# x @ B, one inner final, the sums and the g transposes gathered at the end of a unit, and more zero matmuls with a smaller first piece of A at the start

## The diff under test

At the start the first piece of A is one of eight blocks (it was two), and three more matmuls of zeros stand behind the four that were there. Only two finals lie within units, behind units 5 and 6, so fourteen stand behind unit 7. The seven products of a unit stand in a row, but for x times B, which in units 3 and 4 comes ahead of P4 and in units 5 and 6 behind it. The sums and logits of a duo come at the end of the unit of its x times B, the route in the unit after that, the transposes at that unit's end. ScalarE's exponential comes behind the copy U4 instead of U2. The x loads of a unit stand behind the fourth quarter's (R21), but for the first one.

```diff
-A_FIRST = 2
+A_FIRST = 1
+WARM_UP = 3
...
-    window_final = {(5, "end"): 0, (6, "mid"): 1, (6, "end"): 2, (7, "mid"): 3, (7, "end"): 4}
+    window_final = {5: 0, 6: 1}
...
-    def sums_duo(u):
+    def route_duo(u):
         return duo(u - ROUTE_FROM - 1)
 
-    def g_duo(u):
-        return duo(u - ROUTE_FROM - 2)
...
-                if BxT_duo(u) is not None:
+                if u == ROUTE_FROM:
                     load_x(BxT_duo(u))
                 load_W(u, R21)
                 if BxT_duo(u) is not None:
-                    load_x(BxT_duo(u) + 1)
+                    for b in range(BxT_duo(u) + (u == ROUTE_FROM), BxT_duo(u) + DUO):
+                        load_x(b)
...
# ScalarE
             for u in range(FIRST_FAST, UNITS):
                 copy_chain(u, "P1")
-                early = 4 if (u, "mid") in window_final else 2
-                some_rows(u - 1, 0, early)
-                if g_duo(u) is not None:
-                    copy_GT(g_duo(u))
-                store_final(u - 1, "end")
+                some_rows(u - 1, 0, 2)
                 copy_chain(u, "U2")
-                some_rows(u - 1, early, early + 1)
-                if sums_duo(u) is not None:
-                    exps(sums_duo(u))
+                some_rows(u - 1, 2, 3)
                 copy_chain(u, "P7")
-                some_rows(u - 1, early + 1, early + 2)
+                some_rows(u - 1, 3, 4)
                 copy_chain(u, "U4")
-                some_rows(u - 1, early + 2, 6)
+                if route_duo(u) is not None:
+                    exps(route_duo(u))
+                some_rows(u - 1, 4, 6)
                 if BxT_duo(u) is not None:
                     copy_BxT(BxT_duo(u))
-                store_final(u, "mid")
                 some_rows(u - 1, 6, 8)
+                if route_duo(u) is not None and u < LAST:
+                    copy_GT(route_duo(u))
+                if u in window_final:
+                    act.wait_ge(F_added, 2 * window_final[u] + 2)
+                    store(act, window_final[u])
+            copy_last_rows(act, nc.scalar.copy, rows_copied, rows_at(LAST - 1), 0, 0)
             copy_GT(LAST_DUO)
-            copy_last_rows(act, nc.scalar.copy, rows_copied, rows_at(LAST - 1), 0, 0)
-            store_final(LAST, "end")
             copy_last_rows(act, nc.scalar.copy, rows_copied, rows_at(LAST - 1), 1, 0)
...
# VectorE
                 sum_T4(u)
                 if u == ROUTE_FROM:
                     slot_table()
-                add_window(u, "mid")
-                if sums_duo(u) is not None:
-                    route(sums_duo(u))
+                if route_duo(u) is not None:
+                    route(route_duo(u))
                 parts_C22_C12(u)
                 if u < LAST:
                     sum_T1(u + 1)
-                add_window(u, "end")
-                if u < LAST:
                     part_C21(u)
+                if u in window_final:
+                    add(window_final[u])
...
# TensorE
             for acc in plain_banks[0]:
                 nc.tensor.matmul(acc[:, N:], zeros[:, 0:P], zeros, start=True, stop=True)
+            for _ in range(WARM_UP):
+                nc.tensor.matmul(ps_F[0][:, 0:P], zeros[:, 0:P], zeros[:, 0:P], start=True, stop=True)
...
             for half in range(2):
                 pe.wait_ge(W_first[half], DMA)
                 first_k(half)
+            pe.wait_ge(A_landed[1], DMA)
             here(0, R11)
             for ah in range(2):
                 plain_k(0, 0, 1, ah)
-            pe.wait_ge(A_landed[1], DMA)
...
                 product_P2(u)
-                if sums_duo(u) is not None:
-                    sums_and_logits(sums_duo(u))
-                if g_duo(u) is not None:
-                    g_transposes(g_duo(u))
-                window(u, "mid")
                 product_P6(u)
                 product_P7(u)
                 product_P5(u)
+
+                if BxT_duo(u) is not None and u not in window_final:
+                    BxT_product(BxT_duo(u))
+                product_P4(u)
+                if u in window_final:
+                    BxT_product(BxT_duo(u))
+                    final(window_final[u])
                 if BxT_duo(u) is not None:
-                    BxT_product(BxT_duo(u))
-                window(u, "end")
-                if u == LAST:
-                    g_transposes(LAST_DUO)
-                product_P4(u)
+                    sums_and_logits(BxT_duo(u))
+                if route_duo(u) is not None:
+                    g_transposes(route_duo(u))
             for f in OUTSIDE:
                 final(f)
```

More of the change, by code:

```diff
@@ L127, in BxT_duo @@
         return duo(u - ROUTE_FROM)
-    def sums_duo(u):
+    def route_duo(u):
         return duo(u - ROUTE_FROM - 1)
-    def g_duo(u):
-        return duo(u - ROUTE_FROM - 2)
     LAST_DUO = NB - DUO
-    assert g_duo(LAST) == LAST_DUO - DUO
+    assert route_duo(LAST) == LAST_DUO
     with ExitStack() as ctx:
@@ L463, in copy_GT @@
                 nc.scalar.copy(GT[:, b:b + DUO, :].rearrange("p b s -> p (b s)"), ps_B[:]).then_inc(GT_copied, DUO)
[L465 to L469, removed]
             some_rows(0, 0, 8)
@@ L606, in add @@
                     nc.vector.tensor_tensor(v, v, final_banks[f][j][:], ALU.add).then_inc(F_added, 1)
-            def add_window(u, window):
-                if (u, window) in window_final:
-                    add(window_final[u, window])
             def W_of(u, q):
@@ L875, in AG_spread @@
                                  AG_own[:].rearrange("p a e -> p (a e)"), start=True, stop=True).then_inc(spread_done, 1)
-            def window(u, name):
-                if (u, name) in window_final:
-                    final(window_final[u, name])
             pe.wait_ge(A_landed[0], DMA)
```

## The computation

```python
Bx = jnp.einsum('bni,bri->bnr', x, B[adapter_ids])
y = jnp.einsum('bnr,bor->bno', Bx, A[adapter_ids])          # SCALING is 1
gate_logits = jnp.einsum('bsh,he->bse', y, gate_w)
top_vals, top_idx = jax.lax.top_k(gate_logits, 2)
probs = jax.nn.softmax(top_vals, axis=-1)
w_e = jnp.einsum('bsk,bske->bse', probs, jax.nn.one_hot(top_idx, 8))
out = x + jnp.einsum('bseo,bse->bso', jnp.einsum('bsh,eho->bseo', y, expert_w), w_e)
```

## The kernel as it stood

| what | value |
|---|---|
| time, median of three runs | 156.71 us (156.46 to 158.13) |
| profiled execution: time, span of the trace | 157.09 us, 155.4 us |
| TensorE busy | 148.0 us (95%) |
| VectorE, ScalarE, GpSimd busy | 108.2, 78.1, 25.0 us |
| TensorE's waits, first: products' first operand (A) | 1.7 us |
| TensorE's waits: quarters of W, in two waits of P2 | 0.6 us |
| first product starts, last matmul ends | 5.06 us, 150.81 us |
| DMA moved | 51.73 MB, near 420 GB/s from 10 to 105 us |

### Its profile

One profiled execution on the slowest core, in us unless ns is written; L12 is line 12 of the kernel. 1 busy time (PEld: TensorE's weight loads), 2 busy tenths in 40 slices (PEclk: granted clock), 3 DMA queues, 4 the chain that ended last, 5 costly groups with the idle time before them and its releaser, 6 DMA issues.

```text
span 155.4 us, 2963 instructions
## 1 busy us (share of the span) xinstructions
PE 148.0 (95%) x1134; PEld 91.1 (59%) x1134; DVE 108.2 (70%) x213; ACT 78.1 (50%) x101; POOL 25.0 (16%) x47
## 2 busy tenths in 40 slices
PE   5699999999999999989999999999999999999990
PEld 3433333435666665656565656676666767888880
DVE  4022030063977997599969997799959999998781
ACT  0000029930669869566957695397524879910000
POOL 4000000000008000006000810074010301234310
PEclk9999999999999999999999999999999999999999
DMA  4999999999999999999999999998410303378767
GB/s 109 376 430 424 420 409 422 422 416 395 413 384 342 424 428 422 424 413 420 418 426 411 422 422 416 422 420 293 197 79 2 139 0 135 135 287 336 319 277 270
DMA packets 9661, 51.73 MB, mean 333 GB/s; under 512 B 1328, under 2 KB 1840, under 8 KB 4784
## 3 DMA queue, kind: packets, MB, share of 16 engines
q1 hardware_dynamic: 8496, 48.47, 76.5%
q10 hardware_dynamic: 1152, 3.08, 5.2%
HBM read 43.16 MB, written 8.39 MB: 332 GB/s over the span
## 4 chain that ended last, share of the span: by engine, by line
PE 83%; DMA 9%; DVE 4%; issue 1%; DVEq 0%; SPq 0%
PE ps_X L716 16%; PE ps_W L716 12%; PE ps_F L852 8%; DMA W_sb<-W_dram 6%; PE ps_Y L716 6%; PE ps_Z L716 6%; PE ps_Z L724 6%; PE ps_W L724 5%; PE ps_X L724 4%; PE ps_Y L724 4%; PE ps_B L807 4%; DVE W_sb L619 3%; DMA A_T<-A_dram 3%; PE ps_X L852 2%; PE ps_B L852 2%; PE ps_W L852 2%
## 5 line engine op out<-in xcount | busy, mean ns | idle before, releaser
L619 DVE TENSOR_TENSOR W_sb<-W_sb 128x2048 f32<-128x2048 f32 x24 | 55.0, 2292 | 9.7 <-PE ps_Z L716 5.4
L431 ACT COPY M_sb<-C_sb 32x1024 f32<-32x1024 f32 x28 | 29.2, 1043 | 0.5
L435 ACT COPY M_sb<-C_sb 16x1024 f32<-16x1024 f32 x28 | 29.2, 1043 | 0.5
L716 PE MATMUL ps_X<-W_sb,S 128*64 128x256 f32 x192 | 23.0, 381 | 0.0
L716 PEld LDWEIGHTS ps_X<-W_sb,S 128*64 128x64 f32 x192 | 13.4, 137 | 7.2 <-issue 0.8
L379 POOL COPY B_now<-B_sb 128x128 f32 x8 | 3.0, 376 | 88.0 <-DMA B_sb<-B_dram 44.0
L406 POOL COPY M_now<-M_sb 128x512 f32 x16 | 10.7, 677 | 33.6 <-PE ps_F L852 23.2
L852 PE MATMUL ps_F<-GT,M_now 128*128 128x256 f32 x58 | 14.1, 384 | 0.0
L448 ACT COPY P_sb<-ps_X 128x256 f32<-128x256 f32 x6 | 2.2, 372 | 21.8 <-PE ps_X L716 21.8
L431 ACT ACT_TABLE_LOAD x1 | 1.3, 1283 | 22.5 <-DVE C_sb L672 22.5
L716 PE MATMUL ps_Y<-W_sb,A_T 128*64 128x256 f32 x96 | 11.5, 381 | 0.6 <-DMA W_sb<-W_dram 0.6
(11 more groups left out here) (103 smaller groups left out, 176.3 us busy)
## 6 DMA issues: line engine op xcount, KB each, us to landing
W_sb<-W_dram SPq DMA_DIRECT2D x30, 1024.0 KB, 12.8
x_keep<-x_dram SPq DMA_DIRECT2D x8, 1024.0 KB, 12.0
out_dram<-x_keep SPq DMA_DIRECT2D x10, 512.0 KB, 3.0
out_dram<-x_keep ACTq DMA_DIRECT2D x5, 512.0 KB, 2.7
W_sb<-W_dram SPq DMA_DIRECT2D x3, 512.0 KB, 6.4
W_sb<-W_dram SPq DMA_DIRECT2D x2, 256.0 KB, 4.3
B_sb<-B_dram SPq DMA_DIRECT2D x1, 512.0 KB, 10.0
A_T<-A_dram ACTq DMA_DIRECT2D x2, 160.0 KB, 4.5
```

What stands on the lines that cost most here:

```text
L431: part = nc.scalar.copy(*whole_rows_from(1 - odd, u, range(2), j))
L435: part = nc.scalar.copy(*first_rows_from(odd, u, range(2), j))
L619: nc.vector.tensor_tensor(out, a, b, ALU.subtract).then_inc(W_sums, 1)
L716: return nc.tensor.matmul(acc[e * T:(e + 1) * T, 0:N], lhs[:, e:e + FOUR, :].rearrange("p a r -> p (a r)"), W_sb[buffer_of[u, q]][:, k, e, ...
```

## A guess before measuring

TensorE was taken to bound the kernel, working almost without a break from 5.06 to 150.81 us. The sum 1.4 + 0.5 + 0.6 - 1.8 gave 0.7 us gained: 156.0 us, range 154.2 to 157.7.

## On the chip

About level: a run takes 0.38% more time than it did.

The kernel takes 157.44 us (median; 156.91 to 157.93), against 156.72 us before: a ratio of 1.0038 with a 95% interval of 1.0026 to 1.0050. By the ratio 0.6 us (0.4 to 0.8) are lost, where 0.7 us were forecast to be gained. The time lies within the predicted range, but on the other side of the time before.

The account below looks back on a forecast made before the run.

Parts of the forecast that it names:

- The loss in unit 7: End of unit 7: late transposes and VectorE's later parts and last rows together lose 1.8 us.
- 1.4 us gained at the start: Start: full rate comes sooner, but W's third quarter then holds TensorE up; 1.4 us gained in all, unsurely.
- 0.6 us gained by loading W's fourth quarter (R21) ahead of x: In the units: the two waits for R21 go, as it is loaded ahead of x; 0.6 us gained.
- Fewer breaks between kinds of matmul: In the units: a product behind a break takes 1.88 us, not 1.73; nine breaks become six, 0.5 us gained.
- 1.3 us were forecast for g: Unit 7: transposes can start about 3.0 us behind P5, P4 ends after 1.73; TensorE idles about 1.3 us.
- 0.5 for C21: Behind unit 7: VectorE's parts come later, so C21 holds up the second final by about 0.5 us.
- the way to the other side: Full rate no sooner, start gives only 0.2 us; unit 7's idle time, with later copy of g, 2.5 us: 157.9 us.
- the exponential now waits for P5's copy: Unit 7: the exponential waits for that copy; from the sum behind it to g's end takes 2.0 us.
- some 3 us sooner: Start: with extra zeros and perhaps the smaller A, TensorE was expected at full rate some 3 us sooner.
- the 13 us of the prediction: Start: W's third quarter was estimated to land near 13 us and then hold TensorE up.
- The prediction took full rate at 10.1 us: Start, kernel before: TensorE runs at half its rate from 5.06 to 10.19 us, about 2.5 us lost.

## Looking back

### Why the prediction was wrong

**Main cause of the loss.** The change lost its gain at the end of unit 7, where TensorE stood idle for 2.1 us: 1.03 us for the last g, 0.68 us for the part C21 and 0.41 us for the copy of the transposed g. With one of the outer finals put ahead of those transposes and nothing else changed but the order of the PSUM banks, the kernel took 155.80 us instead of 157.44 us; of the waits 0.4 us were left. By the ratio that is 1.0 us (0.8 to 1.3) faster than before. The kernel before had such a final there, between P5 and the transposes, and none of these waits:

```profile
128.21 1.92 PE ps_F L852 x8
130.13 0.44 PE ps_B L829 x4
```

**The steps that failed.** The loss in unit 7 was forecast, at 1.8 us. What the forecast had wrong is what it set against it: 1.4 us gained at the start, where the runs show 0 to 0.4 us, and 0.6 us gained by loading W's fourth quarter (R21) ahead of x, where the time shows nothing.

A second execution of the kernel before started unit 2 at 35.62 us, as the changed kernel did (35.53 us), and so lets the rest be compared. Starts by the first rows of the units, in us:

| | unit 2 | unit 5 | unit 7 | finals behind unit 7 | last matmul of the chain ends |
|---|---|---|---|---|---|
| before, second execution | 35.62 | 77.91 | 114.12 | 131.73 | 150.14 |
| after | 35.53 | 78.25 | 112.36 | 126.19 | 151.24 |

Behind unit 2 the change loses 1.19 us (115.71 against 114.52). The waits at unit 7's end are +2.12; those for W and for the sum T3 are 0.61 instead of 0.95, -0.34; what remains, 1.19 - 2.12 + 0.34 = -0.59 us, is put down to the work itself, which got shorter.

Point by point:

- *Fewer breaks between kinds of matmul would gain 0.5 us.* Right in size, as far as a remainder shows it: 0.59 us above. A product behind another kind takes 1.88 us, one behind a product 1.73; in the rows the products have tiles of 128*64, the other kinds 128*128 or 128*32. What the 0.15 us consist of is not shown.
- *The transposes would come late in unit 7, 1.8 us in all.* Right in place and nearly in size: 1.3 us were forecast for g and 1.03 measured, 0.5 for C21 and 0.68 measured. The copy of g, 0.41 us, was missing from the sum and stood only in the way to the other side; the change put ScalarE's row copies ahead of it. The reason given for the late g holds for little of it. The step was "the exponential now waits for P5's copy"; VectorE waited for the exponential for 0.17 us. With the exponential moved ahead of that copy it did not wait at all, and g's wait fell only from 1.03 to 0.77 us. (That kernel as a whole took 159.45 us, as its edit also moved a row copy of 1.04 us to where ScalarE is late: in its trace TensorE waits 1.8 us more for ScalarE's copies.) Nearly as late as the exponential is VectorE's own row, which the prediction left out: T2 starts when P3 ends (114.44), T3, C11 and T4 follow until 121.6, and the route takes 4.1 us more, to 125.6. The seven unbroken products end at 124.6. Unbroken, TensorE's unit became shorter than VectorE's row for it. That the size came out nearly right is partly luck: two rows of work happen to end within 0.3 us of each other.
- *The two waits for R21, 0.6 us, would go.* This step failed. They went, but other waits came: for R22 of unit 5 0.45 us and for T3 behind it 0.16 us. R21 of unit 4 waits for its buffer: in the trace after it is issued at 57.08 us, the quarter ahead of it at 47.90. The unit's x loads, which wait for no buffer in the program, now both stand behind it in the same issue queue; the first is issued at 57.45 us instead of 49.22, and DMA fell to 221 GB/s from 59 to 61 us. With the x loads in the order of before, DMA moved 414 GB/s there and no quarter was waited for behind unit 2, but the kernel took the same time, 157.48 us. The reordering was worth nothing that shows. That the dip caused the wait in unit 5 is not shown: two other traces with the changed order (the one with a final ahead of the transposes, and the one with the start of before) have the dip and no such wait, and wait for R21 of unit 3 instead, 0.86 and 0.42 us. The waits for W move from trace to trace.
- *The start would gain 1.4 us.* This step failed, and it is the largest. The changed start alone, put into the kernel before, gained 0.4 us (0.1 to 0.7); taken out of the changed kernel, it made no difference that shows (157.51 us against 157.44 us). The full rate did come some 3 us sooner than in the first trace (6.9 us against 10.1), as forecast, though the 3 us were the author's estimate, and nothing read from the kernel before showed them. TensorE waits 0 to 0.3 us for the first operand A in the five traces with the new start and 1.4 to 1.7 us in the three with the old; no run separates the zeros from the smaller piece of A. One part of why the start is worth so little was foreseen: in the five traces TensorE waits for W's third quarter, and goes on only between 13.3 and 14.1 us (the 13 us of the prediction, too, were an estimate). The other was not. The prediction took full rate at 10.1 us, read from one execution, for a property of the kernel; in a second execution of the same kernel it came at 8.1 us (the first product, too, started 0.34 us earlier), the products with the third quarter started at 13.56 us instead of 14.48, and unit 2 started 0.85 us earlier. In the changed kernel those products started at 13.48 us: against the second execution almost nothing is gained. The granted clock of both traces of the kernel before reads 1.00 at either rate; the distance between matmuls shows the change.

Set against the sum: 1.4 + 0.5 + 0.6 - 1.8 = 0.7 us gained was forecast; the runs show 0 to 0.4, 0.6, 0 to 0.3 and -2.1, which is 0.8 to 1.5 us lost, where the times say 0.6 us (0.4 to 0.8). Some of the difference is in the two executions compared: they took 157.55 and 156.43 us, 1.1 us apart, where the medians are 0.7 us apart. The rest stays open. The way to the other side that the prediction named, a start that gives little and unit 7 with a late copy of g, is what happened, but not for its reason: the full rate did come sooner than in the trace it was read from, and it was the third quarter and the chance of that one execution that left the start with little.

### What to carry to other kernels

When work is taken from between two steps of the busiest engine, ask what was running elsewhere behind it: closing TensorE's gaps turned VectorE's row of sums and routing, until then hidden, into the limit of the last unit, and one independent piece of work put back ahead of the late operand won 1.6 us. Follow the late operand back to when its engine began to work on it, not to the last thing it waited for. And before a gain is read from the first microseconds of one trace, look at a second execution of the same kernel.

### What the runs showed of the hardware

In seven of the eight traces the first products run at half rate and then at full rate: four records of 512 columns take 1.66 us and then 0.86 (kernel before), four of 256 columns 0.85 and then 0.44 (changed kernel). The moment varies: near 10.1 and 8.1 us in two executions of the kernel before, 7.7 us in the changed kernel with the same start, and from 4.9 us or earlier to 7.4 us in five with more zeros ahead. (The earliest is the run with the exponential ahead of U4, whose first two groups of 256 columns start 0.48 us apart from 4.90 us on.) The granted clock reads 1.00 in all of it (in the kernel before, from 5 to 8 us as well, at half rate), so that column does not show the change; the distance between matmuls does. All the same the products with the third quarter of W start between 13.2 and 14.5 us, and unit 2 between 35.25 and 36.47 us, with no clear order by the number of zeros.

With the x loads of unit 4, which wait for no buffer, put in the issue queue behind a quarter that waits for its buffer until 57.08 us, DMA moved 221 instead of 414 GB/s from 59 to 61 us, with the same 51.73 MB to move in all (221 to 303 in four traces with that order, 410 to 434 in four without). The kernel's time did not show it.
